# Attention scores from 64-row matmuls without stacking moves, with an earlier input load and a reordered start

### Which function is being tuned?

```python
# x (8,512,256), ctx (8,1024,256), mask (1,1,512,1024): per key valid or not; 16 heads of 64
def _L0_xattn_ref(query, key, value, mask, w_q, w_k, w_v, w_o):
    q = (query @ w_q).reshape(b, sq, NUM_HEADS, D_KEY).transpose(0, 2, 1, 3)
    k = (key @ w_k).reshape(b, sk, NUM_HEADS, D_KEY).transpose(0, 2, 1, 3)
    v = (value @ w_v).reshape(b, sk, NUM_HEADS, D_VALUE).transpose(0, 2, 1, 3)
    scores = jnp.einsum('bhqd,bhkd->bhqk', q, k) / math.sqrt(D_KEY)
    scores = jnp.where(mask, -jnp.inf, scores)
    attn = jax.nn.softmax(scores, axis=-1)
    out = jnp.einsum('bhqk,bhkd->bhqd', attn, v)
    return out.transpose(0, 2, 1, 3).reshape(b, sq, NUM_HEADS * D_VALUE) @ w_o

def _L0_ffn_ref(x, kernel, bias, a, b):
    w = simulate_quantize_int4(kernel)                  # scale = max(|kernel|) / 7
    y = jnp.einsum('bsd,df->bsf', x, w) + bias
    return y + jnp.einsum('bsr,rf->bsf', jnp.einsum('bsd,dr->bsr', x, a), b)

x = x + _L0_xattn_ref(_layernorm(x), ctx_1024, ctx_1024, mask_1x1xSxS2_bk1, w_q, w_k, w_v, w_o)
x = x + _L0_ffn_ref(_layernorm(x), kernel, bias, a, b)
```

### Which lines change?

The halves of queries and keys stay where ScalarE and VectorE write them: head 2m in rows 0 to 63 and head 2m + 1 in rows 64 to 127 of tile m. The scores of a head are three matmuls of 64 rows in place of two of 128 (the product of the low halves is no longer computed), issued in turns for the two heads of a pair, and the two heads go to different banks of `p_scores`. The stacking DMAs, their buffers and their waits are gone; in their place TensorE waits for the projection itself. The input of a batch is loaded in slot 1 in place of slot 8. The maximum over all of the adapter's kernel is spread by a transpose, a reduction on VectorE and a matmul with a row of ones, in place of GpSimd's all-reduce. GpSimd issues the first gather ahead of the split of the query weight.

```diff
--- before.py
+++ after.py
@@ -142,7 +142,7 @@
 
         f = Layout()
 
-        f_q = [f.take([H, S], fp16) for _ in range(2)]
+        f_q = [f.take([2, HT, S], fp16) for _ in range(2)]
 
         f_raw = Layout()
         raw_w = [f_raw.take([DT * HD]) for _ in range(4)]
@@ -158,10 +158,7 @@
 
         cT_hi = f.take([DT, 2, WINDOW], fp16)
         cT_lo = f.take([DT, 2, WINDOW], fp16)
-        k_pair = f.take([HT, 2, WINDOW], fp16)
-        q_pair_hi = f.take([HT, S], fp16)
-        q_pair_lo = f.take([HT, S], fp16)
-        f_k = [f.take([H, 2, WINDOW], fp16) for _ in range(2)]
+        f_k = [f.take([2, HT, WINDOW], fp16) for _ in range(2)]
 
 
         v_hi = [f.take([H, DH + 1], fp16) for _ in range(2)]
@@ -221,6 +218,7 @@
         p_out = ps_b[0]
         p_lora, p_bias = ps_b[0], ps_a[:, 1, 512:1024]
         p_item = ps_b[1:4]
+        p_max_row, p_max_all = ps_a[0:1, 0, 0:P], ps_a[:, 0, 512:513]
 
 
         ident_made = sem("ident_made")
@@ -232,6 +230,9 @@
         counted = sem("counted")
         setup_dve = sem("setup_dve")
         ffn_max_part = sem("ffn_max_part")
+        ffn_max_turned = sem("ffn_max_turned")
+        ffn_max_row = sem("ffn_max_row")
+        ffn_max_spread = sem("ffn_max_spread")
         ffn_max_all = sem("ffn_max_all")
         aT_made = sem("aT_made")
         aT_copied = sem("aT_copied")
@@ -287,8 +288,6 @@
         item_made = sem("item_made")
         item_hi = sem("item_hi")
         item_done = sem("item_done")
-        k_moved = sem("k_moved")
-        q_moved = [sem(f"q_moved{i}") for i in range(NG)]
         scored = sem("scored")
         max_made = sem("max_made")
         exp_made = sem("exp_made")
@@ -421,12 +420,6 @@
             eng.wait_ge(scaled, W_ORDER.index(i) + 1)
             eng.tensor_tensor(w_lo[i], raw_w[i], w_hi[i], ALU.subtract).then_inc(split_lo[i], 1)
 
-        def ffn_max(pool):
-
-            pool.wait_ge(ffn_max_part, 1)
-            nc.gpsimd.partition_all_reduce(ffn_scale[:, 1:2], ffn_scale[:, 0:1], P,
-                                           bass.bass_isa.ReduceOp.max).then_inc(ffn_max_all, 1)
-
         def ffn_weights(dve):
             steps = [0]
 
@@ -453,32 +446,8 @@
 
 
         def fast_sp(sp):
-            def move_keys(s, done):
-
-                sp.wait_ge(item_done, done)
-                dst = f_k[1 - s.par].rearrange("p (m e) i k -> p m e (i k)", e=2)
-                src = k_pair.rearrange("p m i k -> p m (i k)")
-                for half in range(2):
-                    for e in range(2):
-                        sp.dma_start(dst[half * DH:(half + 1) * DH, :, e, :],
-                                     src[e * DH:(e + 1) * DH, :, :]).then_inc(k_moved, 16)
-
-            def move_queries(s, done, grp):
-
-                sp.wait_ge(item_done, done)
-                dst = f_q[1 - s.par].rearrange("p (m e) q -> p m e q", e=2)
-                m = slice(GROUP // 2 * grp, GROUP // 2 * (grp + 1))
-                for e in range(2):
-                    own, other = slice(e * DH, (e + 1) * DH), slice((1 - e) * DH, (2 - e) * DH)
-                    sp.dma_start(dst[own, m, e, :], q_pair_hi[own, m, :]).then_inc(q_moved[grp], 16)
-                    sp.dma_start(dst[other, m, e, :], q_pair_lo[own, m, :]).then_inc(q_moved[grp], 16)
-
-            s = Start()
             sp.wait_ge(xn_made, ST)
             sp.dma_start(x_in, x_v[1]).then_inc(x_loaded, 16)
-            move_keys(s, ALL_PROJ.index("k3") + 1)
-            for grp in range(NG):
-                move_queries(s, ALL_PROJ.index(f"q{GROUP // 2 * (grp + 1) - 1}") + 1, grp)
 
             def turn_probs(k):
 
@@ -492,14 +461,7 @@
             def slot(s):
                 if s.k < LAST:
                     turn_probs(s.k)
-                if s.k >= 1:
-                    b = s.before()
-                    if "k3" in b.proj:
-                        move_keys(b, b.item(len(b.proj)))
-                    for grp in range(NG):
-                        if f"q{GROUP // 2 * (grp + 1) - 1}" in b.proj:
-                            move_queries(b, b.item(len(b.proj)), grp)
-                if s.u == 8 and s.norm_ahead:
+                if s.u == 1 and s.norm_ahead:
 
                     sp.wait_ge(xn_made, ST * (s.batch + 2))
                     sp.dma_start(x_in, x_v[s.batch + 2]).then_inc(x_loaded, 16)
@@ -557,6 +519,7 @@
                 nc.gpsimd.tensor_tensor(lo_rest, rest, hi_rest, ALU.subtract).then_inc(p_lo_made, 1)
 
             gather(0)
+            split_low(nc.gpsimd, 0)
             gather(1)
             split_low(nc.gpsimd, 3)
             norm(2)
@@ -596,10 +559,8 @@
                     ins = nc.scalar.activation(xT_hi[:, j, :], bank[:, :], ACT.Copy)
                 elif kind == "k":
                     a, z = K_TILES * j, K_TILES * (j + 1)
-                    if j == 0 and s.k >= 0:
-                        act.wait_ge(k_moved, 64 * (s.batch + 1))
                     ins = nc.scalar.activation(
-                        k_pair[:, a:z, 0, :],
+                        f_k[par][:, 0, a:z, :],
                         bank[:, 0:(z - a) * WINDOW].rearrange("p (m k) -> p m k", m=z - a), ACT.Copy)
                 elif kind == "v":
                     n = H // 2
@@ -612,9 +573,7 @@
                         ins = nc.scalar.activation(vr_hi[par][:, 2 * j:2 * j + 2, e, 0:DH], src[:, :, e, :],
                                                    ACT.Copy, scale=span[:, REST_KEEP + e:REST_KEEP + e + 1])
                 else:
-                    if j % 2 == 0 and s.k >= 0:
-                        act.wait_ge(q_moved[j // 2], 64 * (s.batch + 1))
-                    ins = nc.scalar.activation(q_pair_hi[:, j, :], bank[:, :], ACT.Copy)
+                    ins = nc.scalar.activation(f_q[par][:, 0, j, :], bank[:, :], ACT.Copy)
                 ins.then_inc(item_hi, 1)
 
             def exps(k):
@@ -624,7 +583,7 @@
                     act.wait_ge(p_lo_made, k - 1)
                 for h in range(GROUP):
                     ins = nc.scalar.activation(probs[k % 2][:, h, :],
-                                               p_scores[k % 2][:, h // 2, h % 2 * WINDOW:(h % 2 + 1) * WINDOW],
+                                               p_scores[k % 2][:, h % 2, h // 2 * WINDOW:(h // 2 + 1) * WINDOW],
                                                ACT.Exp, bias=neg_max[k % 2][:, h:h + 1], scale=F_EXP)
                 ins.then_inc(exp_made, 1)
 
@@ -717,9 +676,9 @@
                 elif kind == "k":
                     a, z = K_TILES * j, K_TILES * (j + 1)
                     ins = nc.vector.tensor_tensor(
-                        k_pair[:, a:z, 1, :],
+                        f_k[par][:, 1, a:z, :],
                         bank[:, 0:(z - a) * WINDOW].rearrange("p (m k) -> p m k", m=z - a),
-                        k_pair[:, a:z, 0, :], ALU.subtract)
+                        f_k[par][:, 0, a:z, :], ALU.subtract)
                 elif kind == "v":
                     n = H // 2
                     ins = nc.vector.scalar_tensor_tensor(
@@ -734,15 +693,16 @@
                             scalar=span[:, REST_KEEP + e:REST_KEEP + e + 1],
                             in1=vr_hi[par][:, 2 * j:2 * j + 2, e, 0:DH], op0=ALU.mult, op1=ALU.subtract)
                 else:
-                    ins = nc.vector.tensor_tensor(q_pair_lo[:, j, :], bank[:, :], q_pair_hi[:, j, :], ALU.subtract)
+                    ins = nc.vector.tensor_tensor(f_q[par][:, 1, j, :], bank[:, :], f_q[par][:, 0, j, :],
+                                                  ALU.subtract)
                 ins.then_inc(item_done, 1)
 
             def maxima(k):
 
                 dve.wait_ge(scored, k + 1)
                 link(nc.vector.tensor_reduce(
-                    p_max[k % 2].rearrange("p (i e) -> p i e", i=2),
-                    p_scores[k % 2][:, :, 0:2 * WINDOW].rearrange("p i (e k) -> p i e k", e=2), AX.X, ALU.max,
+                    p_max[k % 2].rearrange("p (i e) -> p e i", e=2),
+                    p_scores[k % 2][:, :, 0:2 * WINDOW].rearrange("p e (i k) -> p e i k", i=2), AX.X, ALU.max,
                     negate=True))
                 nc.vector.tensor_scalar(neg_max[k % 2], p_max[k % 2], F_EXP, None, ALU.mult).then_inc(max_made, 1)
 
@@ -891,22 +851,30 @@
                                               wt(2, 1)[:, d, cols]) for d in range(DT)])
                 mm.then_inc(item_made, 1)
 
+            def queries_done(batch, grp):
+
+                last = f"q{2 * grp + 1}"
+                if batch == 0:
+                    return ALL_PROJ.index(last) + 1
+                u = next(u for u in range(NS) if last in PROJ[u])
+                return Slot((batch - 1) * NS + u).item(PROJ[u].index(last), 1)
+
             def scores(k):
 
                 par, t, grp = k // NS % 2, k % NS // NG, k % NG
                 if t == 0:
-                    pe.wait_ge(q_moved[grp], 64 * (k // NS + 1))
-                    if grp == 0:
-                        pe.wait_ge(k_moved, 64 * (k // NS + 1))
```

(26 more changed lines are left out.)

### What does the profiler show before the change?

How to read it: one execution, slowest core, us unless ns; L and a number is a source line. 1 busy time by engine, 2 the same in 40 slices (tenths; PEclk the granted TensorE clock), 3 DMA queues, 4 the chain that set the end, 5 groups by cost and what they waited for, 6 DMA issues and landing times.

```text
span 649.6 us, 14625 instructions
## 1 busy us (share of the span) xinstructions
PE 505.6 (78%) x5296; PEld 392.3 (60%) x5296; DVE 428.5 (66%) x1194; ACT 338.6 (52%) x887; POOL 407.7 (63%) x656
## 2 busy tenths in 40 slices
PE   2127778587969799788979799878979799978864
PEld 1024366366746586567756586567756686667753
DVE  5815665477748677567757775767657777768751
ACT  5514465266546665366546664466536665556530
POOL 2371186477757687478647777568647577779940
PEclk9559899699998999899999999899989999999996
DMA  9117459766996569774996579665997479847840
GB/s 312 42 52 140 91 104 186 174 107 114 151 210 125 103 127 200 160 131 102 176 209 130 99 143 197 135 131 109 194 189 125 85 148 185 173 90 127 146 95 20
DMA packets 220509, 89.91 MB, mean 138 GB/s; under 512 B 172289, under 2 KB 219154, under 8 KB 220434
## 3 DMA queue, kind: packets, MB, share of 16 engines
q1 hardware_dynamic: 219088, 86.54, 68.0%
q0 software_dynamic: 768, 2.10, 1.1%
q10 hardware_dynamic: 578, 0.30, 0.2%
HBM read 15.50 MB, written 4.19 MB: 30 GB/s over the span
## 4 chain that ended last, share of the span: by engine, by line
PE 36%; DVE 28%; ACT 15%; DMA 7%; issue 5%; SPq 5%; POOL 4%; POOLq 0%; DVEq 0%; ACTq 0%
PE ps_b L852 30%; ACT arena L626 8%; DVE ps_a L743 7%; DVE arena L737 5%; DMA arena<-in_x_dram 4%; PE ps_a L907 4%; ACT arena L617 3%; DVE arena L732 2%; ACT arena L612 2%; DVE arena L747 2%; DVE arena L725 2%; SPq L473 2%; DMA arena<-arena 1%; SPq L474 1%; DVE arena L787 1%
## 5 line engine op out<-in xcount | busy, mean ns | idle before, releaser
L852 PE MATMUL ps_b<-arena 128*128 128x65 f16 (+4 forms) x3840 | 386.2, 258 | 58.2 <-DVE arena L787 29.2
L852 PEld LDWEIGHTS ps_b<-arena 128*128 128x128 f16 x3840 | 268.4, 99 | 139.9 <-issue 35.7
L626 ACT ACTIVATE arena<-ps_a,arena 128x160 f32<-128x160 f32 x512 | 159.5, 394 | 152.8 <-DVE arena L747 143.8
L555 POOL TENSOR_TENSOR arena<-arena 128x512 f16<-128x512 f32 x128 | 148.2, 1158 | 0.0
L552 POOL CAST arena<-arena 128x512 f16<-128x512 f32 x128 | 78.2, 611 | 95.4 <-ACT arena L626 89.3
L907 PE MATMUL ps_a<-arena 128*128 128x160 f16 x1024 | 93.3, 235 | 30.8 <-ACT arena L626 24.7
L743 DVE TENSOR_REDUCE ps_a<-ps_a 128x4 f32<-128x640 f32 x128 | 105.3, 823 | 2.5 <-PE ps_a L907 2.5
L907 PEld LDWEIGHTS ps_a<-arena 128*128 128x128 f16 x1024 | 76.5, 99 | 41.7 <-issue 18.7
L570 POOL TENSOR_TENSOR arena<-arena,neg_half 128x1 f32<-128x1 f32 x32 | 17.6, 551 | 96.9 <-DVE arena L800 96.9
L737 DVE TENSOR_TENSOR arena<-ps_b,arena 128x512 f16<-128x512 f32 x64 | 43.8, 689 | 37.3 <-ACT arena L617 36.9
L617 ACT ACTIVATE arena<-ps_b 128x512 f16<-128x512 f32 x64 | 38.3, 601 | 48.9 <-PE ps_b L852 48.9
(11 more groups left out here) (114 smaller groups left out, 423.5 us busy)
## 6 DMA issues: line engine op xcount, KB each, us to landing
arena<-arena SPq DMA_DIRECT2D x128, 128.0 KB, 3.1
arena<-arena SPq DMA_DIRECT2D x32, 320.0 KB, 5.3
arena<-in_x_dram SPq DMA_DIRECT2D x8, 512.0 KB, 4.5
mask_u<-in_x_dram SPq DMA_DIRECT2D x32, 128.0 KB, 2.9
out_dram<-mask_u SPq DMA_DIRECT2D x32, 128.0 KB, 2.3
arena<-arena SPq DMA_TRANSPOSE x128, 3.6
arena<-in_L_xattn_w_k_dram SPq DMA_DIRECT2D x1, 1024.0 KB, 8.5
arena<-in_L_xattn_w_v_dram SPq DMA_DIRECT2D x1, 1024.0 KB, 10.5
```

Of the source, the lines that this page charges most:

```text
L555: nc.gpsimd.tensor_tensor(lo_main, main, hi_main, ALU.subtract)
L626: ins = nc.scalar.activation(probs[k % 2][:, h, :], p_scores[k % 2][:, h // 2, h % 2 * WINDOW:(h % 2 + 1) * WINDOW], ACT.Exp, bias=neg_max ...
L852: mm = nc.tensor.matmul(dst, a, c, start=(first and at == 0), stop=(last and at == n - 1))
```

### What were the times without the change?

| | |
|---|---|
| median of 3 runs | 647.85 us (646.21 to 652.76) |
| the profiled execution | 651.47 us, span 649.6 us, mean granted clock 0.937 |
| TensorE matmul busy | 505.6 us (78%) |
| VectorE busy | 428.5 us (66%) |
| GpSimd busy | 407.7 us (63%) |
| ScalarE busy | 338.6 us (52%) |
| DMA | 89.91 MB; main queue 68.0% of 16 engines' span |
| from 220 to 290 us | TensorE 60.70, VectorE 48.63, GpSimd 48.68, ScalarE 38.65 us of 70 busy; clock 0.98; DMA share 0.78 |

### What was predicted before the run?

TensorE was taken as busiest and nearly setting the pace, with short waits for VectorE and ScalarE. 647.85 less 16 (scores), 22 (load) and 12 (start) gave 598; 4 added for returning waits made 602 us, range 588 to 634.

### What happened to the run time?

The edit saved 6.2% of the run time.

| | before | after |
|---|---|---|
| median | 648.86 us (646.21 to 652.76, 4 runs) | 606.62 us (606.15 to 608.61, 4 runs) |
| ratio, 95% interval | 1 | 0.9382 [0.9344, 0.9421] |
| span of the profiled execution | 649.6 us | 604.8 us |
| TensorE matmul busy | 505.6 us (78%) | 501.0 us (83%) |
| VectorE busy | 428.5 us (66%) | 429.7 us (71%) |

The kernel became 6.2% faster by the ratio, 42.2 us by the medians. Each ratio stands with its 95% interval and differs a little from the quotient of the medians. TensorE's clock has two levels, 1.2 and 2.4 GHz, and the granted clock is given as a share of the higher one.

A forecast was written before the change was run, and what follows sets the result against it.

The forecast's parts named there:

- 16 for the scores: TensorE's score groups: twelve 64-row matmuls, neighbours side by side, cost as six, 70 us for 93.3; 16 of 23 us counted.
- 22 for the input load: VectorE's six waits for a batch's input: loading earlier removes 4.3 us each, 26 us; 22 counted as other waits move in.
- 12 for the start: Kernel start: first gather some 10 us earlier, first scores without moved queries (3.43 us of TensorE idle); 12 us counted.
- 4 back: Whole kernel: 4 us added to the forecast time for waits that return elsewhere.
- eight slots earlier: Input load of a batch: issued that much sooner, its waits should all go, 26 us for six.
- their DMA traffic: Stacking moves: their DMA traffic goes with them, of which nothing was counted.
- The other side: TensorE's scores: 64-row matmuls do not overlap, 140 us for 93.3, kernel 670 us; slower by over 1% given 0.08.

### Why the total was right and its parts were not

The prediction was 602 us as 647.85 less 16 for the scores, 22 for the input load and 12 for the start, with 4 us back; the time is 606.62 us. The total holds; of its terms the start was close, the load was too small (the early load alone gave 31 us), and the scores were wrong (3.6 us by the medians with the other two parts in place, not clear of nothing). That the sum came out is in part luck: one term too small by 9 us stood beside one too large by 12 to 16.

**The main cause is the wait for the input.** VectorE stood 38.3 us in six waits for a batch's input, and TensorE stood 23.4 us behind it. Moved from slot 8 to slot 1 in the old kernel, with nothing else changed, the load took 31 us off (648.55 to 617.60, ratio 0.9504 [0.9461, 0.9546]). The prediction priced all six waits by one that it had looked at: 5.41 us of VectorE, 2.71 us of TensorE idle and 21 matmuls slowed from 2.16 to 3.79 us, 4.3 us a wait and 26 us for six. That wait was the shortest of the six; TensorE's idle times behind them are 7.13, 4.12, 3.13, 2.71, 2.78 and 3.56 us. Four batches in the middle became 4.9 us shorter each (288.3 us became 268.5), and the stretch with the first wait, 8.52 us long and with TensorE idle for 7.13 us, 8.4 us shorter. The list of waits had said that the longest was 8.5 us. The prediction also counted only 22 of its own 26 us, for other waits that would move in; the run gave more than all 26. Its "eight slots earlier" are seven, from slot 8 to slot 1.

**The clock belongs to that wait.** In the old kernel the 21 matmuls behind the 7.13 us of idle TensorE took 4.03 us, and those behind 2.71 us of idle time took 3.79 us, where they take 2.16 us at the full 2.4 GHz. The granted clock was 0.50 from 121.3 to 125.3 us and 0.54 from 338.6 to 342.3 us, behind the two waits, and 1.00 from 343.2 to 345.3 us. With the load early in the old kernel the granted clock is 1.00 from 150 to 500 us in place of 0.98. In the new kernel with the load put back into slot 8 VectorE's first wait was only 2.27 us, TensorE stood 1.36 us, and the 21 matmuls behind took 2.16 us at a clock of 1.00. So the long waits cost TensorE twice, idle and then slow, and this short one only its idle time.

**The start was worth 10.4 us alone; 12 were counted for it and for the first scores' move together.** GpSimd's all-reduce and a 4.04 us split of a weight had kept the first gather until 40.40 us; with both out of its way it starts at 30.78 us in the new kernel. Made alone in the old kernel, this gave 638.15 us (ratio 0.9811 [0.9759, 0.9864]) and a first gather at 31.16 us. The 3.43 us that the first scores had waited for a stacking move do go as well: in the new kernel they follow the projection at once, while the old kernel with the new start and the early load still waits 3.37 us there.

**The 64-row scores were worth nothing in the steady stretch, where 16 us were counted.** A group of scores was eight matmuls of 128 rows and became twelve of 64 rows, and the prediction priced it as six in place of eight, at 91 ns each. The step that failed is that the way into and out of such a group was put at nothing. With 64 rows the first matmul of a group starts 205 ns after the last matmul ahead of it, against 109 ns with 128 rows, and the first matmul behind the group starts 162 ns after the last of it, against 69 (medians over 126 groups). That is 0.19 us more in a group, about 24 us over 128 groups if all of it counted. The rest of the step was right in kind: the two halves of the rows do work side by side. The twelve start in six pairs, 69 ns from pair to pair, as the 128-row ones start 69 ns apart, and with all twelve on one half of the rows they start one by one, 69 ns apart, and the kernel takes 630.48 us, 24 us more. Two steps fewer save 0.14 us in a group, 18 us over 128 groups by the same estimate, where 23 were counted: the 91 ns came from busy time (93.3 us for 1024 matmuls), which holds the tail of a group's last matmul, in which the next work already runs. Together the slot is 0.05 us longer by these medians; two equal slots take 3.42 us with the new scores and 3.36 with the old, and a batch 67.6 against 67.1 us. The Trainium skill's page "TensorEngine Tiling (Array Packing)" says in "Key Properties" that changing the mode drains TensorE. By that rule a group of 64-row matmuls between 128-row work would pay on both sides, and the trace agrees with 0.10 us on the way in and 0.09 us on the way out; that it is a drain no run here shows.

**Dropping the moves seems to pay only through the load.** The moves put the halves of queries and keys on the rows that the 128-row scores need. The prediction counted nothing for their DMA traffic, and with the load early that holds: 27 MB less, and the old kernel with the new start and the early load, moves and old scores kept, takes 610.19 us (ratio 0.9406 [0.9383, 0.9430]) against 606.62 (0.9382 [0.9344, 0.9421]) for the whole change. With the load late, the same step from old scores with moves to new scores without them is worth 24.7 us (638.15 to 613.44). No run dropped the moves alone, but the traces point to where it comes from: four moves stood ahead of the load in SyncE's queue and took 2.7 to 3.8 us of it each time, and VectorE's six waits for the input fell from 36.3 to 13.2 us. The prediction named that queue as a cause of the wait, and did not see that two parts of the change each remove most of the same wait, so that their gains do not add.

**The other side did not come.** The prediction's strongest way to a slower kernel had the 64-row matmuls not overlapping, with 47 us more for TensorE and 670 us in the end. They do overlap. With all twelve on one half of the rows they do not, and a group is 0.93 us long in place of 0.52, which is 53 us over 128 groups; yet that kernel takes 630.48 us, 24 us more than the new kernel, from which it differs in this alone. The rest went into time in which TensorE had waited: its two largest steady waits fell from 27.6 to 10.3 us (for VectorE's split of the normed tile ahead of the adapter) and from 20.8 to 11.9 us (for the exponentials), 26 us together.

Still open: how the twelve come to start in pairs also when the program has three of one head ahead of three of the other, what makes the way into and out of a 64-row group longer, and how the few microseconds that the new scores and the dropped moves bring together are divided; no run separated those two.

### What carries over to other kernels?

Price a back-to-back group of matmuls from the last start ahead of it to the first start behind it, not by its busy time, which here made 69 ns look like 91. Short groups of 64-row matmuls between 128-row work paid 0.19 us a group here for the change, more than the 0.14 us of the two saved steps; by these numbers only a longer group would pay, which no run tried. Look for a load that is issued just ahead of its use behind other work in the same queue: the engine that waits for it can stop the engine that sets the pace, and the clock can fall on top of it; moving one line took 31 us off. Price every such wait, not the one at hand: here the one looked at was the shortest of six. Where two parts of a change shorten the same wait, measure them in a table of two by two before crediting either.

### What did the runs show of the hardware?

- 64-row matmuls (160 columns, fp16, each with its weight load) on one half of the rows start 69 ns apart, as 128-row ones do. Spread over both halves they start in pairs, 69 ns from pair to pair, whether the program takes the halves in turns or three and three.
- The first 64-row matmul behind 128-row work starts 205 ns after the last start ahead of it, against 109 ns for a 128-row one; 128-row work starts 162 ns after the last 64-row matmul, against 69 ns.
- After 7.13 and 2.71 us without a matmul the next 21 took 4.03 and 3.79 us, at a granted clock of 0.50 and 0.54; after 1.36 us they took the usual 2.16 us, at 1.00.
